# Four graph layers on 128 graphs: plain fp32 products in the last two pairs, inputs dense by pair, new engine orders, and one row sum on TensorE

## What was changed

For pairs 6 and 7 the products of `wgcn` and `watt` are made as plain fp32 products (`weigh_whole`): `agg_f32` takes the whole of the aggregate from ScalarE, and the VectorE subtraction drops out for those pairs. For pair 7 the row sums of the attention matrix are made by a matmul with one column of ones (`row4` in `PE_ORDER`) in place of a reduction on VectorE. x, adj and the weight blocks lie in HBM pair by pair (block by block), each pair dense. There are 28 dummy matmuls where there were 29, at other places. All timetables and `BANK` are new, the high and the low part of weight block 0 are made in two halves, and the sum of two weight columns (`awsum`) has a place in GpSimd's timetable. `SCORES_LATER` is 0, so the code that it selects isn't used. The orders are shown here for the steps at the start and at the end of the work.

```diff
 SP_ORDER = {
-    "ldsm": [0],
-    "ldx": [(1, 2), 3, 9, 10, 11, 19, 20, 27],
-    "ldw": [4, 7, 8, 14, 22, 25, 26],
-    "ldwv": [5],
-    "ldbk": [6],
-    "lda": [12, 13, 16, 17, 18, 23, 24, 28],
+    "ldx": [(0, 1), 2, 9, 10, 17, 18, 19, 20],
+    "ldwv": [3],
+    "ldsm": [4],
+    "ldw": [5, 6, 7, 23, 25, 26, 27],
+    "ldbk": [8],
+    "lda": [11, 13, 14, 15, 16, 22, 24, 28],
...
 PE_ORDER = {
-    "sconst": [0],
-    "turn0": [(1, 2), 4, 12, 14, 27, 29, 58, 62],
-    "score": [3],
-    "w2": [5, 6, 19, 20, 36, 37, 69, 70],
+    "turn0": [(0, 1), 4, 14, 17, 30, 31, 47, 62],
+    "score": [2],
+    "sconst": [3],
+    "w2": [5, 6, 20, 21, 35, 36, 64, 65],
...
-    "agg3": [56, 64, 65, 77, 95, 109, 113, 115],
-    "wgcn": [66, 67, 72, 80, 101, 112, 116, 117],
-    "late": [78],
-    "s4row": [82, 83, 99, 108, 114, 122, 123, (127, 128)],
-    "agg4": [93, 96, 110, 118, 119, 125, 129, (131, 132)],
-    "watt": [111, 120, 121, 124, 126, 130, 133, (134, 135)],
+    "agg3": [67, 68, 75, 79, 95, 109, 113, (114, 116)],
+    "wgcn": [73, 74, 78, 83, 97, 112, 117, (119, 120)],
+    "s4row": [93, 94, 105, 108, 115, 123, 125, (130, 132)],
+    "agg4": [101, 102, 110, 118, 121, 127, 128, (134, 137)],
+    "watt": [111, 122, 124, 126, 129, 131, 133, (138, 139)],
+    "row4": [None, None, None, None, None, None, None, (135, 136)],
 }
...
-WARM_UPS = {('sconst', 0): 7, ('turn0', 0): 12, ('turn0', 1): 4, ('score', 0): 4, ('turn0', 2): 2}
+WARM_UPS = {('turn0', 0): 16, ('turn0', 1): 2, ('score', 0): 6, ('turn0', 2): 2, ('w2', 0): 2}
 WARM_BANK = 7
+
+SCORES_LATER = 0
+WHOLE_GCN = (6, 7)
+WHOLE_ATT = (6, 7)
+SUMS_ON_PE = (7,)
...
+        agg_f32 = sb("agg_f32", [P, len(WHOLE_GCN) + len(WHOLE_ATT), chunks, G, P]) if WHOLE_GCN or WHOLE_ATT else None
+
+        def whole(s, p):
+            return agg_f32[:, WHOLE_GCN.index(p) if s == 3 else len(WHOLE_GCN) + WHOLE_ATT.index(p)]
+
+        def is_whole(s, p):
+            return p in (WHOLE_GCN if s == 3 else WHOLE_ATT)
...
             def load_x(p, lo, hi):
-                sp.dma_start(xs[:, p, lo:hi, :], x[:, p, lo:hi, :])\
+                sp.dma_start(xs[:, p, lo:hi, :], x[p, :, lo:hi, :])\
...
-                sp.dma_start(adj_sb[:, p, :, :], adj[:, p]).then_inc(adj_landed[p], 16)
+                sp.dma_start(adj_sb[:, p, :, :], adj[p]).then_inc(adj_landed[p], 16)
...
-                sp.dma_start(wts[:, n, :], w[:, n, :]).then_inc(w_landed[n], 16)
+                sp.dma_start(wts[:, n, :], w[n]).then_inc(w_landed[n], 16)
...
             def agg_hi_copy(s, p, lo, hi):
-                wait(act, f"agg{s}_ps", G * p + hi)
+                act.wait_ge(done[f"agg{s}_ps"], G * p + hi)
+                if is_whole(s, p):
+                    act.copy(whole(s, p)[:, :, lo:hi, :], by_chunk(f"agg{s}", p, lo, hi)).then_inc(done[f"agg{s}_hi"], hi - lo)
+                    return
...
             def rrow4_(p, lo, hi):
-                wait(dve, "row4", G * p + hi)
-                dve.reciprocal(rrow4[:, p, lo:hi], row4[:, p, lo:hi]).then_inc(done["rrow4"], hi - lo)
+                if p in SUMS_ON_PE:
+                    wait(dve, "row4_ps", G * SUMS_ON_PE.index(p) + hi)
+                else:
+                    dve.wait_ge(done["row4"], G * p + hi)
+                sums = of_graphs("watt", p, lo, hi, feat, feat + 1).rearrange("p b o -> p (b o)") if p in SUMS_ON_PE else row4[:, p, lo:hi]
+                dve.reciprocal(rrow4[:, p, lo:hi], sums).then_inc(done["rrow4"], hi - lo)
...
+            def weigh_whole(dst, s, p, b, n, first=True):
+                for c in range(chunks):
+                    last = pe.matmul(dst, whole(s, p)[:, c, b, :], wts[:, n, c * feat:(c + 1) * feat], start=(first and c == 0),
+                                     stop=(c == chunks - 1), skip_group_check=True)
+                return last
...
             def wgcn(p, lo, hi):
                 bank_free("wgcn", p, lo, hi, ("gcn_sum", G * p + hi))
...
-                wait(pe, "agg3_lo", G * p + hi)
+                if is_whole(3, p):
+                    pe.wait_ge(done["agg3_hi"], G * p + hi)
+                    for b in range(lo, hi):
+                        last = weigh_whole(by_graph("wgcn", p, b), 3, p, b, WGCN, first=(b == lo))
+                    last.then_inc(done["res3_ps"], hi - lo)
+                    return
+                pe.wait_ge(done["agg3_lo"], G * p + hi)
...
+            def row4(p, lo, hi):
+                bank_free("watt", p, lo, hi, ("y", G * p + hi))
+                pe.wait_ge(done["alpha4"], G * p + hi)
+                for b in range(lo, hi):
+                    last = pe.matmul(of_graph("watt", p, b, feat, feat + 1), alpha4_t[:, p % RING, b, :], ones[:, 0:1], start=True,
+                                     stop=True, skip_group_check=True)
+                last.then_inc(done["row4_ps"], hi - lo)
+
             def watt(p, lo, hi):
-                bank_free("watt", p, lo, hi, ("y", G * p + hi))
+                if p in SUMS_ON_PE:
+                    pe.wait_ge(done["rrow4"], G * p + hi)
+                else:
+                    bank_free("watt", p, lo, hi, ("y", G * p + hi))
...
-                wait(pe, "agg4_lo", G * p + hi)
+                if is_whole(4, p):
+                    pe.wait_ge(done["agg4_hi"], G * p + hi)
+                    for b in range(lo, hi):
+                        weigh_whole(of_graph("watt", p, b, 0, feat), 4, p, b, WATT).then_inc(done["res4_ps"], 1)
+                    return
+                pe.wait_ge(done["agg4_lo"], G * p + hi)
```

More of the change, by code:

```diff
@@ new lines @@
+    "score": [2],
+    "sconst": [3],
[4 rows of a table added]
+    "trT": [12, 13, 27, 28, 48, 59, 80, 84],
+    "tin": [15, 16, 32, 33, 51, 63, 87, 88],
+    "tout": [18, 19, 34, 37, 55, 72, 89, 90],
+    "late": [22],
+    "amT": [29, 38, 39, 50, 70, 71, 91, 92],
[4 rows of a table added]
+    "wgcn": [73, 74, 78, 83, 97, 112, 117, (119, 120)],
[3 more added lines that the diff above has]
+    "row4": [None, None, None, None, None, None, None, (135, 136)],
@@ L80 @@
[L80 to L89, removed]
+    "h0": [(0, 1), 4, 20, 25, 38, 39, 64, 82],
@@ new lines @@
+    "h0hi": [(2, 3), 8, 28, 29, 46, 47, 73, 85],
+    "whi": [(5, 6), 9, 10, 55, 56, 68, 81],
+    "uhi": [7],
+    "s0c": [11, 12, 31, 32, 54, 57, 89, 93],
+    "bhi": [13],
[3 rows of a table added]
+    "trans": [21, 22, 41, 42, 67, 79, 107, 108],
+    "trt": [23, 24, 43, 44, 70, 84, 109, 112],
+    "inner": [26, 27, 48, 52, 74, 86, 116, 117],
+    "later": [40],
+    "amt": [45, 60, 61, 78, 103, 105, 123, 125],
+    "h2": [49, 50, 65, 72, 91, 111, 128, 129],
+    "h2hi": [58, 63, 76, 77, 97, 113, 131, 132],
+    "hwagg": [66, 71, 80, 83, 106, 130, 138, 139],
[4 rows of a table added]
@@ L90 @@
+    "lth": [121, 124, 141, 144, 154, 162, 165, (174, 176)],
+    "e4": [126, 127, 142, 145, 155, 164, 166, (175, 177)],
+    "a4hi": [133, 134, 149, 160, 167, 168, 171, (178, 179)],
+    "outl": [180],
 }
 DVE_ORDER = {
[4 rows of a table removed]
-    "consts": [11],
-    "h0lo": [(13, 14), 17, 36, 40, 74, 75, 135, 136],
-    "wlo_d": [15, 18, 19, 62, 71, 89, 188],
[5 rows of a table added]
+    "wlo_d": [(14, 15), 19, 20, 90, 91, 107, 121],
     "ulo": [16],
+    "consts": [17],
     "blo": [21],
-    "att": [29, 31, 64, 68, 107, 113, 164, 165],
@@ L103 @@
[L103 to L106, removed]
[12 rows of a table removed]
-    "gpre": [138, 140, 153, 167, 205, 232, 239, 243],
[10 rows of a table removed]
+    "att": [27, 28, 57, 58, 94, 114, 151, 153],
+    "rrow": [29, 30, 61, 71, 100, 118, 152, 155],
+    "deg": [32, 34, 36, 44, 67, 68, 116, 129],
+    "x1": [42, 62, 84, 85, 111, 140, 183, 184],
+    "stats2": [45, 73, 86, 87, 112, 147, 185, 186],
@@ L130 @@
+    "degmax": [46, 47, 50, 51, 69, 70, 120, 139],
+    "rdeg": [59, 65, 74, 75, 80, 81, 136, 166],
[10 rows of a table added]
+    "gpre": [143, 154, 159, 175, 197, 237, 242, (251, 257)],
[10 rows of a table added]
 }
 POOL_ORDER = {
[3 rows of a table removed]
-    "self": [12, 24, 29, 48, 49, 53, 71, 77],
[4 rows of a table removed]
-    "gscale": [27, 40, 41, 47, 59, 81, 86, 88],
-    "resc": [32, 39, 44, 45, 72, 73, 79, 80],
[3 rows of a table removed]
+    "rstd0": [(0, 1), 2, 4, 5, 6, 7, 8, 14],
+    "awsum": [3],
[4 rows of a table added]
+    "self": [21, 23, 27, 37, 45, 48, 63, 73],
+    "gt": [24, 36, 41, 46, 59, 70, 76, 77],
+    "resc": [28, 34, 44, 53, 54, 72, 81, 93],
@@ L146 @@
+    "rstd3": [38, 39, 50, 52, 62, 79, 87, (89, 90)],
+    "gscale": [42, 43, 51, 55, 64, 80, 88, (91, 92)],
[3 rows of a table added]
 }
 BANK = {
-    "score": [0],
-    "sconst": [0],
-    "late": [1],
[3 rows of a table removed]
-    "trT": [2, 7, 5, 2, 4, 4, 2, 5],
-    "w10": [(4, 5), (0, 1), (6, 7), (0, 1), (6, 7), (0, 1), (0, 1), (6, 7)],
-    "amT": [5, 5, 3, 1, 0, 4, 2, 7],
[3 rows of a table removed]
[L161 to L164, removed]
+    "score": [2],
@@ L165 @@
+    "sconst": [3],
+    "late": [0],
[3 rows of a table added]
+    "trT": [0, 1, 0, 1, 1, 1, 1, 3],
```

(184 more changed lines are left out.)

111 lines of the change are left out of this document (47 added, 64 removed), and 102 rows, old and new, of tables (ACT_ORDER, BANK, DVE_ORDER, PE_ORDER).

## The computation

```python
h = maximum(layernorm(x), 0);  x = x + L0(h, adj)   # transition = adj * exp(leaky(sj + si)), row-normalised
                                                    # relu(sum over k of transition^k h Wk[k] + bk[k]), k = 0, 1, 2
h = maximum(layernorm(x), 0);  x = x + L1(h, adj)   # relu([h, adj h / deg] W^T)
h = maximum(layernorm(x), 0);  x = x + L2(h, adj)   # relu(D^-1/2 (adj + I) D^-1/2 h kernel + bias)
h = maximum(layernorm(x), 0);  x = x + L3(h, adj)   # s = h w a; A = exp(leaky(8 tanh((s_i + s_j) / 8))) * adj
                                                    # A = A / rowsum(A) * rowsum(adj);  A h w
```

## Where the time went without the edit

| | |
|---|---|
| median of 3 runs | 155.71 us (155.66 to 155.91) |
| profiled execution: its time, its span | 155.91 us, 154.2 us |
| spans of the 8 cores | 153.4 to 154.2 us |
| TensorE (PE) busy | 146.8 us, 95% of the span, 924 instructions |
| VectorE (DVE) busy | 111.2 us, 72%, 433 instructions |
| ScalarE (ACT) busy | 97.4 us, 63%, 232 instructions |
| GpSimd (POOL) busy | 57.7 us, 37%, 119 instructions |
| moved by DMA | 7.94 MB, 6253 packets |

### Its profile

The page is one execution under the profiler, slowest core; times in us unless marked ns, Lnnn a source line. Parts: engine busy times, 40 slices in busy tenths (PEclk is TensorE's granted clock), DMA queues, the critical chain, the costliest instruction groups (busy, mean ns, idle before and its releaser), DMA issues. The chain is left out here.

```text
span 154.2 us, 3308 instructions; the slowest of 8 cores (153.4 to 154.2 us)
## 1 busy us (share of the span) xinstructions
PE 146.8 (95%) x924; PEld 131.8 (85%) x924; DVE 111.2 (72%) x433; ACT 97.4 (63%) x232; POOL 57.7 (37%) x119
## 2 busy tenths in 40 slices
PE   7999999999999999999999999999999998987991
PEld 7999888888899888888999888888998897987891
DVE  1604864899476368655679978558799899999993
ACT  3306797579793595528764588763896499168920
POOL 3400030163421703946426310190596260625420
PEclk9999999999999999999999999999999999999999
DMA  3899996000000000000000000000000001001263
GB/s 109 180 209 258 293 220 203 4 0 0 4 0 0 4 0 4 0 0 0 2 4 0 2 0 0 4 0 0 0 2 4 0 4 68 4 0 64 74 204 136
DMA packets 6253, 7.94 MB, mean 52 GB/s; under 512 B 726, under 2 KB 4188, under 8 KB 6236
## 3 DMA queue, kind: packets, MB, share of 16 engines
q1 hardware_dynamic: 6092, 7.62, 18.1%
q10 hardware_dynamic: 144, 0.13, 0.2%
HBM read 5.65 MB, written 2.10 MB: 50 GB/s over the span
## 5 line engine op out<-in xcount | busy, mean ns | idle before, releaser
L391 POOL TENSOR_TENSOR rstd<-var_eps,minus_half 128x2 f32<-128x2 f32 (+1 forms) x34 | 23.9, 709 | 64.3 <-DVE var_eps L642 64.2
L463 ACT ACTIVATE h_of<-xs,shift,rstd 128x256 f32<-128x256 f32 x48 | 26.0, 601 | 12.3 <-DVE shift L647 11.9
L631 DVE BATCH_NORM_STATS2 stats<-xs 128x6 f32<-128x256 f32 x64 | 23.4, 412 | 3.6 <-DMA xs<-in_x 3.5
L812 PE MATMUL banks<-wts_hi,agg_hi 128*128 128x256 f32 x64 | 19.0, 297 | 0.6 <-DVE agg_lo L702 0.6
L812 PE MATMUL banks<-wts_hi,agg_lo 128*128 128x256 f32 x64 | 18.0, 281 | 0.0
L812 PE MATMUL banks<-wts_lo,agg_hi 128*128 128x256 f32 x64 | 18.0, 281 | 0.0
L678 DVE SCALAR_TENSOR_TENSOR xs<-banks,xs 128x512 f32<-128x512 f32 x16 | 11.0, 687 | 7.1 <-PE banks L950 4.4
L812 PE MATMUL banks<-wts_hi,h2t_hi 128*128 128x512 f32 x32 | 13.1, 411 | 0.0
L655 DVE TENSOR_TENSOR h0t_lo<-banks,h0t_hi 128x512 fp32r<-128x512 f32 (+1 forms) x9 | 5.6, 630 | 10.3 <-ACT h0t_hi L496 7.4
L812 PEld LDWEIGHTS banks<-wts_hi,agg_hi 128*128 128x128 f32 x64 | 12.1, 189 | 0.9 <-issue 0.8
L812 PE MATMUL banks<-wts_hi,h2t_lo 128*128 128x512 f32 x32 | 12.6, 394 | 0.0
(11 more groups left out here) (113 smaller groups left out, 388.8 us busy)
## 6 DMA issues: line engine op xcount, KB each, us to landing
xs<-in_x SPq DMA_DIRECT2D x7, 256.0 KB, 8.2
wts<-in_w SPq DMA_DIRECT2D x7, 256.0 KB, 6.0
out<-xs SPq DMA_DIRECT2D x7, 256.0 KB, 2.4
adj_sb<-in_adj SPq DMA_DIRECT2D x8, 128.0 KB, 7.7
xs<-in_x SPq DMA_DIRECT2D x2, 128.0 KB, 2.3
wv_t_sb<-in_wv_t SPq DMA_DIRECT2D x1, 256.0 KB, 5.2
w_att_t_sb<-in_w_att_t SPq DMA_DIRECT2D x1, 256.0 KB, 6.1
gcn_bias_row<-in_b_gcn SPq DMA_DIRECT2D x1, 128.0 KB, 7.6
```

Of the source, the lines that this page charges most:

```text
L391: pool.tensor_tensor(rstd[:, s, p, lo:hi], var_eps[:, s, p, lo:hi], minus_half[:, 0:hi - lo], ALU.pow)\
L463: last = act.activation(h_of[s][:, p % RING, b, :], xs[:, p, b, :], ACT.Relu, bias=shift[:, s, p, b:b + 1], scale=scale[:, p, b:b + 1])
L631: last = dve.bn_stats(stats[:, s, p, b, :], xs[:, p, b, :])
L812: last = pe.matmul(dst, left[:, c, b, :], right(c), start=(first and c == 0 and i == 0), stop=(closes and c == chunks - 1 and i == 2), ski ...
```

## Timing with the edit

The kernel now needs 0.89% less time.

The kernel takes 154.31 us (154.26 to 154.33, 4 runs) where the kernel before takes 155.69 (155.45 to 155.91) beside it: a ratio of 0.9911, 95% interval 0.9894 to 0.9929, so 1.4 us faster. The profiled execution took 154.26 us, its slowest core's span is 152.5 us (before 154.2). Ratios and intervals leave out the executions in which a core or a die showed a lower granted clock and ended late: 158.59 us with the new start alone, 170.44 us with rounded products, 156.83 us with the new start and loads, 161.42 us without the dense inputs, and two of the kernel before.

The account below looks back on a forecast made before the run. It took VectorE as the fuller engine in the last two pairs and TensorE as nearly the limit after the start. 155.7 - 1.0 (end) - 1.4 (start) = 153.3 us, range 151.0 to 155.4.

Parts of the forecast that it names:

- one unbroken stretch of dummies: At the start: dummies ahead of the first transposes may start products up to 2 us sooner, else 0.5; counted 1.4 us.
- this passes to the end: After the start: TensorE is then nearly the limit, so the earlier products shorten the whole kernel by 1.4 us.
- priced the dense inputs at nothing: Loads at the start: dense inputs gain nothing, since 12 us of dummies hide most of the loading.
- 1.0 us of gain at the end: Last two pairs: VectorE loses 2.7 us of subtractions, TensorE gains about 1.2 us of work; net gain 1.0 us.
- VectorE being the fuller engine: From 125 to 150 us: VectorE busy 23.93 of 25 us, TensorE 22.31; TensorE full only in the last 5 us.
- The work terms: Last two pairs: plain matmul steps 0.217 us, rounded 0.12; four products add about 1.2 us to TensorE.
- The strongest way to the other side: Whole end limited by TensorE, 1.2 us paid in full, start gives nothing: 156.9 us; slower was given 0.12.

Follow-up runs that it names:

- the new start alone: Kernel before with only TensorE's start changed: 16 dummies in one stretch ahead of the first transposes, score constant behind the scores; 155.75 us, ratio 0.9998.
- rounded products: Changed kernel with the plain products of pairs 6 and 7 taken back to rounded ones, their low-part subtractions restored on VectorE; 156.12 us, ratio 1.0028.
- the new start and loads: Kernel before with the changed TensorE start, load order, dense inputs and `awsum` place; all else as before; median 154.67 us, ratio 0.9891.
- the old start put back: Changed kernel with TensorE's earlier start: score constant first, 7 dummies ahead of it and 12 behind, 29 in all; 156.24 us, ratio 1.0039.
- the plain products alone: Kernel before with only the plain fp32 products of pairs 6 and 7, four low-part subtractions dropped, row sums left on VectorE; 155.66 us, ratio 1.0002.

## Review

### Why the prediction was right in its direction and 1.0 us off in its size

The main cause: TensorE's first product of real work starts 1.7 us earlier on the slowest core (12.91 us against 14.60), and the rest of the work takes as long as before, 139.6 us. It starts earlier because TensorE's faster step comes earlier and the new loads bring the second graph in time for it. The forecast was 2.4 us of gain, 1.4 were measured.

The forecast said that one unbroken stretch of dummies might bring the faster step of TensorE earlier, up to 2 us, and counted 1.4 us. That is what happened: a dummy half takes 0.21 us at first and 0.11 us once TensorE is at its upper level, a ratio of two like that of its levels, 1.2 and 2.4 GHz, and the first entry of the granted clock in the traces stands where the step halves (10.5 us on the slowest core before, 5.0 us after). With the seven dummies, then a few matmuls of one column, then twelve dummies, the step fell at 8.8 to 10.5 us; with sixteen in a row it fell at 4.1 to 6.8 us. The Trainium skill (TensorE: Matmul & The Clock Gate, section "What's actually happening") has the lower level as the default and calls the point of the rise variable from run to run. The trace agrees in that even the cores of one execution differ, as those figures show. With the old start put back into the changed kernel it took 156.24 us, and in one execution of that the two cores whose step fell at 5.3 us ended at 151.8 and 151.9 us, the six whose step fell at 9.5 to 10.5 us at 154.1 us or later. The old start leaves the rise to chance: over its four executions 17 of 32 cores ended by 152.1 us, but each execution had a core at 154.4 us or later, and the slowest core is the time. With sixteen dummies in a row the step fell by 7.2 us on all 40 cores of five traces. Whether it is the unbroken stretch that does it, or the larger number of dummies in front, wasn't tried apart.

The forecast said that this passes to the end because TensorE is nearly the limit. It does: the earlier product shows in full in the span (154.2 to 152.5 us).

The forecast priced the dense inputs at nothing, since the dummies hide the loading. This step failed. With the old inputs the changed kernel took 155.52 us, ratio 0.9964 (0.9932 to 0.9996), so about 0.8 of the 1.4 us hang on them. Once the dummies are short they no longer hide the loads: with the new start alone and the old loads the kernel took 155.75 us, as before, because in its profiled execution x of the second pair on the slowest cores landed at 8.0 and 8.1 us, VectorE's order held the second graph behind it, and TensorE idled up to 2 us. The new start and the new loads are both needed: each without the other took as long as the kernel before or longer (155.75 us with the start alone, 156.24 us with the old start in the changed kernel). With the two together on the kernel before, two of four runs took 153.55 and 153.58 us, the later work's products and orders being unchanged, 2.2 us of gain; in the other two some cores showed a lower clock, so this size rests on two runs.

The forecast counted 1.0 us of gain at the end, VectorE being the fuller engine and losing 2.7 us of work to 1.2 us more on TensorE. This is the term that cost the size: the plain products alone gave 155.66 us, ratio 1.0002 (0.9992 to 1.0012). The work terms were right (a plain product steps by 0.216 us where 0.217 was forecast, TensorE +1.2 us). The failed step was to take VectorE's share of busy time for the limit: of TensorE's waits there 0.6 us were for a subtraction, and they went, but 1.8 us were for the scores of the last layer, which VectorE makes among its other work, and 1.6 us of them stayed. The idle time saved was about 1.1 us, just what the plain products cost. With the new orders and the row sums too, the wait for the scores is 0.5 us, yet the stretch behind the first product is no shorter than before; against 139.0 us with only the start changed it is 0.6 us longer. Which of the later parts takes that back wasn't tried.

So the sum came near by luck: the start with its loads gave 2.2 us where 1.4 were counted for it, and all the later parts took back 0.7 us (154.31 against 153.57) where 1.0 us of gain was counted. Two misses of opposite sign made an error of 1.0 us.

The strongest way to the other side, 156.9 us with the end paying its 1.2 us in full and the start giving nothing, was near in its number with the old start put back: 156.24 us. Its mechanism wasn't there: the stretch behind the first product was 139.8 us, only 0.2 us more than before.

### What to carry to other kernels

Read dummies and other fillers by their step, not by the busy share, and find the point where the step halves on every core and in more than one execution, since the slowest core is what counts. What a filler hid comes to light when it shrinks, so loads and an in-order engine behind them have to be looked at again. An engine that is 96% busy over a stretch needn't be its limit: sum the other engine's waits by what ends them, and count only those that the removed work ends.

### What the runs showed of the hardware

- At the start of every trace here TensorE runs at half rate while the windows print a granted clock of 1.00; only the count tells (10 to 12 instructions in 2 us against 19 or 20). The trace has no entry of the clock for that time: the first one stands where the step halves, at 10.5 us on the slowest core of the kernel before and 5.0 us on that of the changed kernel.
- With seven dummies, a few matmuls of one column (1.3 us from 4.18 us on) and then twelve dummies, the step halved at 8.6 to 10.5 us on 21 of the 24 cores of three traces and by 5.4 us on the other three; with sixteen in a row at 3.9 to 7.2 us on all 40 cores of five traces.
- In one execution a core did 1.6 us of matmuls of one or two columns and 0.7 us of dummies, then idled from 11.0 to 12.8 us; its granted clock was at the lower level, 0.50, from 11.4 to 18.2 us, and its span was 3 us longer than the others'. The Trainium skill (TensorE: Matmul & The Clock Gate, section "Loop structure matters more than you think") has a wait for a load ahead of the matmuls bring the clock down; this core agrees, as it waited for its first weights. But another core, with the new start alone, idled 2.0 us (7.7 to 9.6 us) and its clock stayed at 1.00, so the length of the wait alone doesn't tell.
- A plain fp32 product of 256 columns steps by 0.216 us in each of its two instructions, a rounded one by 0.119 us in one: three rounded products (0.36 us) against one plain (0.43 us) cost TensorE 0.07 us less.
